# Chunk transposes on VectorE and a Newton reciprocal root on GpSimd in a spectral tokenizer

**Profile.** How to read it: one execution, slowest core, us unless ns; L and a number is a source line. 1 busy time by engine, 2 the same in 40 slices (tenths; PEclk the granted TensorE clock), 3 DMA queues, 4 the chain that set the end, 5 groups by cost and what they waited for, 6 DMA issues and landing times. The chain is left out here.

```text
span 7283.7 us, 138664 instructions
## 1 busy us (share of the span) xinstructions
PE 6646.5 (91%) x43858; PEld 4046.1 (56%) x43858; DVE 4623.6 (63%) x7185; ACT 4419.8 (61%) x8385; POOL 3747.0 (51%) x1364
## 2 busy tenths in 40 slices
PE   8999899999899999899999899999999578888888
PEld 3444566666666666666666544444444255555555
DVE  8999577777477776577776333333333477777774
ACT  5666467666466666576665577777777444444443
POOL 8999277787278786377875244444444100000000
PEclk9999999999899999999999999999999778888888
DMA  2333455554555554555554311111111333333330
GB/s 98 111 114 111 174 163 166 167 166 160 179 167 166 165 169 157 184 167 167 165 167 163 108 54 49 48 48 49 53 48 48 101 84 75 75 75 75 75 75 3
DMA packets 595494, 835.11 MB, mean 115 GB/s; under 512 B 450408, under 2 KB 491496, under 8 KB 529768
## 3 DMA queue, kind: packets, MB, share of 16 engines
q1 hardware_dynamic: 595432, 834.33, 36.7%
HBM read 477.60 MB, written 356.58 MB: 115 GB/s over the span
## 5 line engine op out<-in xcount | busy, mean ns | idle before, releaser
L958 POOL TENSOR_TENSOR sb_rstd<-sb_var,sb_minus_half 128x16 f32<-128x16 f32 x1280 | 3690.1, 2899 | 2007.9 <-DVE sb_var L909 1010.7
L700 DVE TENSOR_TENSOR sb_unit<-H,sb_rstd 128x512 f32<-128x512 f32 x768 | 528.9, 689 | 684.4 <-POOL sb_rstd L958 546.2
L517 PE MATMUL H<-sb_conv_block,sb_act_in 128*128 128x128 f32 x6144 | 826.6, 283 | 8.8 <-DVE sb_unit L700 6.7
L517 PEld LDWEIGHTS H<-sb_conv_block,sb_act_in 128*128 128x128 f32 x6144 | 732.6, 192 | 124.6 <-issue 115.4
L622 ACT ACTIVATE sb_act_px<-sb_unit 128x512 f32<-128x512 f32 x768 | 483.9, 630 | 493.6 <-DVE sb_unit L706 493.5
L2329 POOL TENSOR_TENSOR blk_pos<-blk_pos,blk_mag 128x260 f32<-128x260 f32 x32 | 23.1, 743 | 1307.9 <-ACT blk_mag L1987 1307.9
L645 ACT ACTIVATE sb_act_out<-TC 128x512 f32<-128x512 f32 x768 | 447.7, 583 | 181.7 <-PE TC L532 181.7
L921 DVE COPY sb_act_out<-TC 128x512 f32<-128x512 f32 x256 | 177.0, 691 | 595.4 <-PE TC L767 595.4
L784 PE MATMUL M<-sb_dense,sb_fc_w 128*64 128x512 f32 x2048 | 521.5, 608 | 30.5 <-ACT sb_dense L867 25.5
L703 DVE TENSOR_TENSOR sb_unit<-sb_unit,sb_gain_row 128x512 f32<-128x512 f32 x768 | 531.4, 692 | 26.2
L706 DVE TENSOR_TENSOR sb_unit<-sb_unit,sb_shift_row 128x512 f32<-128x512 f32 x768 | 531.4, 692 | 26.1
(11 more groups left out here) (276 smaller groups left out, 12747.1 us busy)
## 6 DMA issues: line engine op xcount, KB each, us to landing
act_scratch<-sb_act_out SPq DMA_DIRECT2D x256, 1024.0 KB, 3.9
sb_act_in<-act_scratch SPq DMA_DIRECT2D x256, 1024.0 KB, 5.3
spectrum_in<-sb_f_sb SPq DMA_DIRECT2D x512, 78.0 KB, 1.8
sb_x_in<-spectrum_in SPq DMA_DIRECT2D x48, 832.0 KB, 4.4
spectrum_out<-sb_y_sb SPq DMA_DIRECT2D x48, 832.0 KB, 4.6
sb_z_in<-spectrum_out SPq DMA_DIRECT2D x512, 78.0 KB, 5.1
blk_rows_b<-scan_rows SPq DMA_DIRECT2D x128, 260.0 KB, 6.3
blk_rows_bb<-scan_rows SPq DMA_DIRECT2D x128, 260.0 KB, 7.2
```

The costliest lines, as they stand in the source:

```text
L517: e.matmul(H[j][:, 128 * u:128 * u + 128], act_in[p][:, 128 * b:128 * b + 128], conv_block[:, :], start=(u == 0), stop=False, skip_group_c ...
L700: e.tensor_tensor(rows, H[k][:, :].rearrange("p (y c) -> p y c", c=C), rstd[k][:, :].unsqueeze(2).to_broadcast([128, 16, C]), ALU.mult).th ...
L958: e.tensor_tensor(rstd[j][:, :], var[j][:, :], minus_half[:, :], ALU.pow).then_inc(rstd_ready, 1)
```

**Timings so far.**

| what | value |
|---|---|
| time, median of 3 runs | 7286.9 us (7282.3 to 7293.79) |
| profiled execution, span | 7283.7 us; no time of its own is listed beside those of the three runs |
| TensorE (PE) busy | 6646.5 us, 91% |
| VectorE (DVE) busy | 4623.6 us, 63% |
| ScalarE (ACT) busy | 4419.8 us, 61% |
| GpSimd (POOL) busy | 3747.0 us, 51% |
| DMA | 835.11 MB, mean 115 GB/s |

**Computes.**

```python
def _L0_tok_ref(x, ...):                       # x: (128, 64, 64, 3)
    h = layer_norm(x @ fc0_w + fc0_b, ln0_g, ln0_b)          # 32 channels
    h = transpose(h, (0, 3, 1, 2))
    for i in range(4):
        x1 = spectral_conv(h, w1, w2)          # 2D FFT, 24 x 12 modes mixed over channels, inverse
        x2 = einsum('bchw,oc->bohw', h, conv_w[i]) + conv_b[i]
        h = transpose(x1 + x2, (0, 2, 3, 1))
        h = layer_norm(h, ln_g[i], ln_b[i])    # (x - mu) * rsqrt(var + 1e-5) * g + b, over channels
        if i < 3: h = gelu(h)
        h = transpose(h, (0, 3, 1, 2))
    h = gelu(h @ fc1_w + fc1_b); h = gelu(h @ fc2_w + fc2_b)
    return (h @ fc3_w + fc3_b)[..., 0]         # (128, 64, 64)

h = _L0_tok_ref(...)
h = concatenate([cls_tok, h], axis=1)          # then a scan layer, attention and a mixture of experts
h = h + _L0_attn_ref(_layernorm(h), ...)
h = h + _L0_ffn_ref(_layernorm(h), ...)
```

**Patch.** The chunk, once multiplied by its root, is transposed by VectorE in 32 x 32 blocks (`turned`), so that channels lie on partitions; gain, shift and gelu (in the first pass gain and shift alone) are one ScalarE activation with a scale and a bias per partition, straight into `act_out` (`channels`); a second block transpose on VectorE brings the chunk back to pixels for the forward transform (`pixels`). TensorE's chunk transposes go, and the bank `TC` becomes the second half of the transform's target. The layout of `act_out`, its scratch and the token load changes with it; the store is four transfers a pair. In the last pass `turned` writes `act_out` itself. The root is a bit guess on VectorE (`seed`) and three Newton steps of GpSimd products over 32 columns, two chunks at a time, in place of one power of 16 columns per chunk.

```diff
 # pool_step
-            for j in range(4):
-                e.wait_ge(var_ready, g0 + j + 1)
-                e.tensor_tensor(rstd[j][:, :], var[j][:, :], minus_half[:, :], ALU.pow).then_inc(rstd_ready, 1)
+            for h in range(2):
+                y, s, half_var = (tile[:, 32 * h:32 * h + 32] for tile in (rstd_all, root_gap, var_all))
+                done = 11 * (2 * it + h)
+                e.wait_ge(seeded, 2 * it + h + 1)
+                e.tensor_tensor(s, y, y, ALU.mult).then_inc(root_step, 1)
+                for k in range(3):
+                    e.wait_ge(root_step, done + 4 * k + 1)
+                    e.tensor_tensor(s, s, half_var, ALU.mult).then_inc(root_step, 1)
+                    e.wait_ge(root_step, done + 4 * k + 2)
+                    e.tensor_tensor(s, three_halves[:, :], s, ALU.subtract).then_inc(root_step, 1)
+                    e.wait_ge(root_step, done + 4 * k + 3)
+                    if k < 2:
+                        e.tensor_tensor(y, y, s, ALU.mult).then_inc(root_step, 1)
+                        e.wait_ge(root_step, done + 4 * k + 4)
+                        e.tensor_tensor(s, y, y, ALU.mult).then_inc(root_step, 1)
+                    else:
+                        e.tensor_tensor(y, y, s, ALU.mult).then_inc(rstd_ready, 2)
 # dve_mid (dve_first has the same helpers in another order)
+            def seed(c, h):
+                e.wait_ge(var_ready, c + 2)
+                bits = mybir.dt.int32
+                e.tensor_scalar(rstd_all[:, 32 * h:32 * h + 32].bitcast(bits), var_all[:, 32 * h:32 * h + 32].bitcast(bits),
+                                -0.5, ROOT_SEED, ALU.mult, ALU.add).then_inc(seeded, 1)
+            def turned(c, k):
                 e.wait_ge(unit_ready, c + 1)
-                e.tensor_tensor(rows, rows, gain_row[:, :].unsqueeze(1).to_broadcast([128, 16, C]),
-                                ALU.mult).then_inc(scaled, 1)
-                e.wait_ge(scaled, c + 1)
-                e.tensor_tensor(rows, rows, shift_row[:, :].unsqueeze(1).to_broadcast([128, 16, C]),
-                                ALU.add).then_inc(affine_ready, 1)
+                at_least(e, act_ready, c - 1)
+                e.transpose(ut[k % 2][:, :], unit[k % 2][:, :]).then_inc(ut_ready, 1)
+            def pixels(c, q, k):
+                e.wait_ge(act_ready, c + 1)
+                at_least(e, fx_done, c - 1)
+                e.transpose(act_px[k % 2][:, :].rearrange("p (q r x) -> p q r x", q=4, r=4),
+                            act_out[q][:, :].rearrange("p (q x j r) -> p j q r x", q=4, x=32, j=4)[:, k]).then_inc(px_ready, 1)
+            if front:
+                variance(g0, 0)
+                variance(g0 + 1, 1)
+                seed(g0, 0)
+            if back:
+                pixels(g0 - 2, 1 - p, 2)
+                pixels(g0 - 1, 1 - p, 3)
+            if front:
+                variance(g0 + 2, 2)
+                normal(g0, 0)
+                variance(g0 + 3, 3)
+                seed(g0 + 2, 1)
+                normal(g0 + 1, 1)
+                turned(g0, 0)
+                turned(g0 + 1, 1)
+                normal(g0 + 2, 2)
+                pixels(g0, p, 0)
+                turned(g0 + 2, 2)
+                normal(g0 + 3, 3)
+                turned(g0 + 3, 3)
+                pixels(g0 + 1, p, 1)
 # act_mid
-                e.activation(act_px[k % 2][:, :], unit[k % 2][:, :], gelu).then_inc(px_ready, 1)
...
-                e.activation(act_out[q][:, 512 * k:512 * k + 512], TC[:, :], ACT.Copy).then_inc(act_ready, 1)
+            def channels(c, q, k, stored):
+                e.wait_ge(ut_ready, c + 1)
+                if k == 0:
+                    at_least(e, st_a[q], 64 * stored)
+                e.activation(act_out[q][:, :].rearrange("p (q x j r) -> p j q r x", q=4, x=32, j=4)[:, k],
+                             ut[k % 2][:, :].rearrange("p (q r x) -> p q r x", q=4, r=4), ACT.Gelu, bias=shift_col[:, 0:1],
+                             scale=gain_col[:, 0:1]).then_inc(act_ready, 1)
 # pe_mid: order after (to_channels is gone in all passes)
+            if back2:
+                turn(it - 2)
             if front:
                 conv(0)
             if back2:
                 forward_y(it - 2)
             if front:
                 inverse_x(0)
                 inverse_x(1)
                 conv(1)
             if back:
+                forward_x(g0 - 4, 0, it - 1)
+            if front:
+                inverse_y(it, 0)
+                inverse_y(it, 1)
                 conv(2)
                 conv(3)
             if back:
+                forward_x(g0 - 3, 1, it - 1)
+            if front:
+                inverse_y(it, 2)
+                inverse_y(it, 3)
+            if back:
+                forward_x(g0 - 2, 2, it - 1)
+                forward_x(g0 - 1, 3, it - 1)
 # pe_mid conv: the taps are read with a step of 16 elements
+                taps = act_in[p][:, :].rearrange("p (x j r) -> p j r x", j=4, r=4)[:, j]
+                rows = H[j][:, :].rearrange("p (q r c) -> p r q c", q=4, r=4)
+                for r in range(4):
+                    e.matmul(rows[:, r], taps[:, r], conv_block[:, :], start=(r == 0), stop=False, skip_group_check=True)
 # dve_last
-                e.tensor_copy(act_out[q][:, 512 * k:512 * k + 512], TC[:, :]).then_inc(act_ready, 1)
+                e.transpose(act_out[q][:, 512 * k:512 * k + 512], unit[k % 2][:, :]).then_inc(act_ready, 1)
 # sp_store_act
-            e.dma_start(act_d[n], act_out[p][:, :]).then_inc(st_a[p], 16)
+            rows = act_out[p][:, :].rearrange("p (q f) -> p q f", q=4)
+            for b in range(4):
+                e.dma_start(act_d[n][:, :, b].rearrange("q c f -> c q f"), rows[C * b:C * b + C]).then_inc(st_a[p], 16)
```

More of the change, by code:

```diff
@@ L33 @@
 EPS = 1e-5
+ROOT_SEED = float(0x5F3759DF - (1 << 22))
 def constants():
@@ L117, in const @@
             return table[0:r, a:b]
-        act_d = nc.dram_tensor("act_scratch", (pairs, 128, PX), F32).ap()
+        act_d = nc.dram_tensor("act_scratch", (pairs, 4, C, 4, CH), F32).ap()
         x_d = nc.dram_tensor("spectrum_in", (NI, NY, 4 * C * NK), F32).ap()
@@ L152, in build_tokenizer @@
         square = [sb(f"square{p}", [128, 16 * (C + 1)]) for p in range(2)]
[L153 to L156, removed]
+        var_all = sb("var_all", [128, 64])
+        rstd_all = sb("rstd_all", [128, 64])
+        root_gap = sb("root_gap", [128, 64])
+        var = [var_all[:, 16 * k:16 * k + 16] for k in range(4)]
+        rstd = [rstd_all[:, 16 * k:16 * k + 16] for k in range(4)]
+        gain_col = sb("gain_col", [128, 1])
+        shift_col = sb("shift_col", [128, 1])
+        ut = [sb(f"ut{p}", [128, CH]) for p in range(2)]
         act_px = [sb(f"act_px{p}", [128, CH]) for p in range(2)]
-        minus_half = sb("minus_half", [128, 16])
+        three_halves = sb("three_halves", [128, 32])
         unit = [sb(f"unit{p}", [128, CH]) for p in range(2)]
@@ L310, in lift, with forward_x @@
                          start=True, stop=True).then_inc(h_ready, 1)
-            def to_channels(c, k):
+            def forward_x(c, k, pr):
+                bank = (TP, TC)[k // 2]
                 e.wait_ge(px_ready, c + 1)
[L314 to L325, removed]
+                if k % 2 == 0:
+                    at_least(e, gathered, 2 * pr - 1 + k // 2)
                 at = 16 * (k % 2)
@@ L386, in act_first, with images_out @@
             g0 = 4 * it
+            def images_out():
+                for u in range(2):
+                    e.wait_ge(a_done, 2 * it + u + 1)
+                    e.activation(image_t[p][0:96, 128 * u:128 * u + 128], M[u][0:96, 0:128],
+                                 ACT.Copy).then_inc(v_ready, 1)
             def squares(c, j):
@@ L408, in spectrum @@
                 e.wait_ge(f2_done, pr + 1)
-                at_least(e, st_x[q], stored)
+                at_least(e, st_x[q], 32 * stored)
                 e.activation(f2_sb[q][:, :], M[1][0:112, 0:16 * T26], ACT.Copy).then_inc(f2_ready, 1)
[L412 to L415, removed]
-                e.activation(act_out[q][:, 512 * k:512 * k + 512], TC[:, :], ACT.Copy).then_inc(act_ready, 1)
+            if back2:
+                channels(g0 - 6, p, 2, P - 1)
+            if back:
+                squares(g0 - 2, 2)
+            if back2:
+                gather(0, it - 2)
             if front:
[L419 to L422, removed]
+                images_out()
             if back2:
-                channels_out(g0 - 5, p, 3)
-                gather(1, it - 2)
+                channels(g0 - 5, p, 3, P - 1)
             if back:
                 squares(g0 - 1, 3)
+                channels(g0 - 4, 1 - p, 0, P if p else P - 1)
             if front:
                 squares(g0, 0)
-            if back:
-                channels_out(g0 - 4, 1 - p, 0)
+            if back2:
+                gather(1, it - 2)
+            if front:
+                squares(g0 + 1, 1)
             if back2:
@@ L435, in act_first @@
```

(121 more changed lines are left out.)

231 lines of the change are left out of this document (83 added, 148 removed).

**Predicted.** The prediction took VectorE with its idle waits for roots to bound the middle pairs at 13.2 us, with no first-pass gain. Its sum was 7287 - 250 (middle passes) - 90 (last pass), about 6950 us, range 6780 to 7240 us.

**Outcome.** New time over old: 1.0845, so slower.

The kernel takes 7904.26 us (median of 4 runs, 7902.66 to 7905.2) against 7286.94 us before: ratio 1.0845, 95% interval 1.083 to 1.086, 617 us slower. The stages, from the first to the last squaring of each, in us (the middle passes with the two mixings between them).

| stage | before | after | contiguous, one Newton step, extra products |
|---|---|---|---|
| first pass | 738.3 | 889.8 | 725.5 |
| three middle passes | 3037.4 | 3359.8 | 2700.4 |
| last pass | 1599.4 | 1751.7 | 1534.0 |

A forecast was written before the change was run, and what follows sets the result against it.

The forecast's parts named there:

- TensorE in the middle passes: Middle pairs, 14.49 us: without four chunk transposes of 0.55 us, 12.3 us of TensorE remain, 12.8 with the gather wait.
- VectorE's sixteen operations at 0.69 us: First pass: sixteen operations a pair, 11.1 us, and two seeds; middle pairs: sixteen operations and two seeds, 11.3 us.
- The root, forecast 3.0 us: Root on GpSimd: twelve products in sequence, each 176 ns for 32 columns, handover about 0.25 us, some 3.0 us.
- The straight line from 98 ns (1 column) to 743 ns (260): GpSimd product in the root: interpolated between one column and 260, giving 176 ns for 32 columns.
- 11.3 us and twice 0.9 us: Middle pair: VectorE's operations and seeds plus its idle time, taken as 13.2 us; saving 1.3 us on 192 pairs, 250 us.
- The path named for the slow side: Middle pairs: dependent GpSimd product 0.35 us, root 4.2 us, pair 15.5 us, kernel near 7400 us; chance of slower 0.12.
- The first pass, forecast unchanged: First pass, about 11.8 us a pair: GpSimd's load leaves, VectorE still needs 11.1 us and two seeds; no gain.
- The last pass, forecast 90 us faster: Last pass, TensorE busy 1540 of 1600 us: four transposes leave each of 64 pairs, 141 us, of which 90 counted.

**Why the prediction was wrong.**

The forecast was about 6950 us, 337 us faster; the kernel became 617 us slower. The main cause is a cost the sum did not hold: the change lays the activations out so that the convolution's weights, the activation's output and the second transpose's input are 16 float32 elements (64 bytes) apart. With those accesses made contiguous and all else as changed the kernel took 7431 us, 473 us less. That is still 2% over the kernel before, so two further causes remain: the root's time, hidden until then, and TensorE's clock in the first pass.

- **TensorE in the middle passes, forecast 12.3 us of work and 12.8 us with the wait for the gather: the step that failed.** The chunk transposes did go, 2.2 us a pair. But a convolution chunk went from about 1.0 to 1.9 us, so four chunks gave back 3.4 us, and the pair became 16.14 us instead of 14.49: 15.3 us of work and 0.88 us of wait. With the convolution's weights alone contiguous the kernel took 7620 us; its middle passes gave back 69 us, against 232 us with all three accesses contiguous. The convolution's new output order in `H` costs nothing that shows: with contiguous weights and one Newton step its product took 283 ns, as before the change. With all three accesses contiguous and one Newton step in place of three a pair took 12.7 us, so the rest of this step held. The diff showed the step of 16; the sum charged the convolution its old price.
- **VectorE's sixteen operations at 0.69 us: right for one transpose, wrong for the other.** Read in order, a block transpose of 128 x 512 took 688 ns; read 16 elements apart, 1030 ns, and 688 ns again once its input was contiguous. ScalarE's activation, which the sum did not price, took 1257 ns strided and 808 ns contiguous.
- **The root, forecast 3.0 us: mis-sized.** Each product took 252 ns, and 0.33 us from start to start, so twelve took 3.9 us. The straight line from 98 ns (1 column) to 743 ns (260) gave too little, and its lower end, 98 ns, was a fill of one column and not a product. (The forecast's 11.3 us and twice 0.9 us also make 13.1 us a pair, not 13.2, about 20 us over 192 pairs.) The path named for the slow side, a dependent product of 0.35 us and a pair of 15.5 us, was nearly the case once the strides were gone: a middle pair of about 14.9 us (with contiguous accesses the middle passes took 3127.5 us; less two mixings of 141 us that is 948 us a pass, over 63.75 pairs). It was not what made the kernel slow: with one Newton step in place of three the changed kernel took 7887 us, 17 us less, because TensorE was full. With contiguous accesses the same cut was worth 436 us, from 7431 to 6995 us.
- **The first pass, forecast unchanged: it lost 152 us, half of it (77 us) to TensorE's clock.** The forecast looked at GpSimd and VectorE and put TensorE at nothing. In this pass TensorE fell from 91% busy to about 77%, with an idle gap of 2 to 3 us ahead of one lift of a pair, and its granted clock from 1.00 to a mean of 0.84: for part of the time it is at 1.2 instead of 2.4 GHz, and two products of the lift then take 2.07 us instead of 1.12. TensorE's work lies on the loop through squaring, variance and product: four extra products, 3.7 us a pair at the end of an iteration, lengthened the pair by 2.9 us. Those products left the gap (2.59 us) and the clock stayed at 0.84. Two extra products in the gap itself brought the clock to 1.00 and the pass from 890 to 813 us; with contiguous accesses and one Newton step, from 865 to 725 us, under the 738 us of before. The 75 us that remain in the first of these are put down to the strides by estimate alone: at the full clock VectorE is 93% busy, and four strided transposes a pair, 1013 ns in this pass against 670 contiguous, are about 88 us over 64 pairs. Whether the gap came from the missing transposes or from the new order of work, which changed with them, no run separates. The Trainium skill has a rule for this in "TensorE: Matmul & The Clock Gate", section "What's actually happening": "the default state is throttled, and activity releases the throttle". The trace agrees where the activity filled the gap, 0.84 to 1.00; the four products at the other place, more activity still, left the clock at 0.84.
- **The last pass, forecast 90 us faster: the gain of the missing transposes was there, the price of the stride was missing.** It became 152 us slower; with the convolution's weights alone contiguous it ran in 1538 us, 214 us less and 61 us under the kernel before.

Pricing the strides alone would not have saved the forecast, as the 7431 us without them show. With contiguous accesses, one Newton step and the clock held the kernel took 6854 us; that this lies near 6950 us is luck, as it is another kernel with a shorter root.

On the stride, the Trainium skill says in "SBUF — State Buffer", section "Door 1: The DMA port swizzle", that SBUF has lines of 16 bytes and that an access that crosses to a new line pays, so that four float32 elements are the free step. The rows agree that a step of 16 is not free: 310 against 192 ns, 1030 against 688 ns, 1257 against 808 ns. No run here tried a step of four.

What stays open: how far a layout can give ScalarE, VectorE and the convolution contiguous accesses and the convolution its pixels in the reference's order; the contiguous kernels here took them as they lay.

**What to carry to other kernels.**

When a change moves a layout, price every reader and writer of the tile at its new step, the weight loads of TensorE too; the operation's old row is only its price in the old layout. A delay that hides behind a full engine (here the root, 17 us) comes out when that engine is relieved (436 us), so parts have to be tried together as well as alone. After a change that leaves TensorE idle gaps, read its granted clock: here it fell to a mean of 0.84 and lengthened a loop that runs through TensorE. Extra work helped only in the gap (77 and 140 us less); put elsewhere it cost 187 us.

**What the runs showed of the hardware.**

- A 128 x 128 float32 weight load took 192 ns in order and 310 ns with a step of 64 bytes.
- A float32 block transpose of 128 x 512 on VectorE took 688 ns reading in order and 1030 ns reading with a step of 64 bytes; an activation of that shape took 808 ns writing in order and 1257 ns writing with that step.
- A GpSimd product of 128 x 32 took 252 ns, one of 128 x 260 about 740 ns; in a dependent chain the small one came every 0.33 us. A power of 128 x 16 took 2899 ns.
- A pass with more TensorE work ran faster: 725 against 865 us, the granted clock at 1.00 against 0.75. The extra work filled an idle gap; extra work that left the gap left the clock at 0.84.
